# Reordered loads, low parts, gram quarters and last moves in an embedding and interaction kernel

## What was changed

The early loads all go through SyncE's queue, and unit 0's one-hot ids go ahead of its table halves. Unit 0's low part is made in halves, and unit 1's matmuls take the low part of its second table last. The quads move down by about half a unit each, and the dense transposes stand behind unit 1. The parts of the last pick are spread evenly among the first gram's quarters. Two quads of tile 2 go ahead of tile 1's gram. Tile 2's h1 steps and h2 halves stand among the quarters of the last gram, with fewer filler matmuls behind. The sixteen blocks of each half of the last moves are dealt to VectorE (6), ScalarE (5) and GpSimd (5). VectorE takes h2 ahead of the moves of tiles 1 and 2. The orders of ScalarE and VectorE follow.

```diff
...
@@ -255,6 +262,9 @@
 
             sp.dma_start(ids_sb[:, :, :], ids).then_inc(ids_in, 16)
             load_ids_row(0)
+            n = CHUNKS[0] // 2
+            sp.dma_start(first_half(table, 0), picks[:, 0:n, :]).then_inc(half_in, 16)
+            sp.dma_start(first_half(table, 1), picks[:, n:2 * n, :]).then_inc(table_in[0], 16)
             load_ids_row(1)
             for i in UNITS[1]:
                 load_table(i)
@@ -280,6 +290,29 @@
             sp.dma_start(out.rearrange("b o -> o b"), y_all[:, :]).then_inc(out_done, 16)
             sp.wait_ge(out_done, 16)
 
+        MOVES_S, MOVES_V = (2, 3), (0, 1)
+
+        LAST_MOVES = [(s, b) for s in range(QUAD) for b in range(QUAD)]
+        LAST_MOVES_V, LAST_MOVES_S, LAST_MOVES_P = LAST_MOVES[0::3], LAST_MOVES[1::3], LAST_MOVES[2::3]
+
+        def chunk_groups(chunk):
+            return slice(chunk * CHUNK_GROUPS, (chunk + 1) * CHUNK_GROUPS)
+
...
+        def move_blocks(copy, t, s, blocks, groups):
+
+            for b in blocks:
+                last = copy(pairs[SLOT * b:SLOT * (b + 1), t % 2, :, s, groups],
+                            merged[SLOT * s:SLOT * (s + 1), t % 2, b:MERGED:QUAD, groups])
+            return last
+
         @block.gpsimd
         def _(pool):
             nc.gpsimd.iota(row_of[:, :], [[P, max(CHUNKS)]], base=0, channel_multiplier=1).then_inc(row_of_made, 1)
@@ -299,22 +332,14 @@
                             bass.IndirectOffsetOnAxis(ap=ids_sb[:, t, GATHERED[i]:GATHERED[i] + 1].bitcast(u32), axis=0),
                         ).then_inc(gathered[t][q], 16)
 
...
+
+            t = TILES - 1
+            pool.wait_ge(h1_ready, 2 * (t - 1))
+            for chunk in range(GRAM_CHUNKS):
+                pool.wait_ge(merge_made, t * GRAM_CHUNKS + chunk + 1)
+                for s, b in LAST_MOVES_P:
+                    last = move_blocks(nc.gpsimd.tensor_copy, t, s, [b], chunk_groups(chunk))
+            last.then_inc(moved_p, 1)
 
         @block.scalar
         def _(act):
@@ -325,20 +350,11 @@
                 act.wait_ge(table_in[i], 16)
                 nc.scalar.copy(table_of(table_hi, i), table_of(table, i)).then_inc(hi_made, 1)
 
-            def load_first():
-
-                half = CHUNKS[0] // 2
-                act.dma_start(table_of(table, 0)[:, 0:half, :], picks[:, 0:half, :]).then_inc(half_in, 16)
-                act.dma_start(table_of(table, 0)[:, half:, :], picks[:, half:CHUNKS[0], :]).then_inc(table_in[0], 16)
-
             def make_first_hi():
-                half = CHUNKS[0] // 2
                 act.wait_ge(half_in, 16)
-                nc.scalar.copy(table_of(table_hi, 0)[:, 0:half, :],
-                               table_of(table, 0)[:, 0:half, :]).then_inc(half_made, 1)
+                nc.scalar.copy(first_half(table_hi, 0), first_half(table, 0)).then_inc(half_hi_made, 1)
                 act.wait_ge(table_in[0], 16)
-                nc.scalar.copy(table_of(table_hi, 0)[:, half:, :],
-                               table_of(table, 0)[:, half:, :]).then_inc(hi_made, 1)
+                nc.scalar.copy(first_half(table_hi, 1), first_half(table, 1)).then_inc(hi_made, 1)
 
             def make_onehot(j):
                 act.wait_ge(ids_row_in[j], 16)
...
@@ -423,16 +438,15 @@
                     nc.scalar.activation(h1[:, k, :], h1_ps[1][:, k - 2, :], ACT.Relu, bias=b1_sb[:, k:k + 1],
                                          scale=1.0).then_inc(h1_made_s, 1)
 
-            load_first()
             make_first_hi()
             act.wait_ge(row_f_made, 1)
             make_onehot(0)
             make_hi(1)
             make_hi(2)
             make_hi(3)
+            make_onehot(1)
+            take_pick(0)
             make_hi(4)
-            take_pick(0)
-            make_onehot(1)
             take_dense()
             for j in range(2, LAST):
 
@@ -442,11 +456,11 @@
                 make_onehot(j)
                 if j == 2:
                     take_quad(0, 0)
+                if j == 3:
                     take_quad(0, 1)
-                if j == 3:
                     take_quad(0, 2)
+                if j == 4:
                     take_quad(0, 3)
-                if j == 4:
                     take_quad(1, 0)
             make_onehot(LAST)
             take_pick(LAST - 1)
@@ -458,22 +472,22 @@
             base(0, 1)
             take_last(1)
             moves(0)
+            take_quad(2, 0)
+            take_quad(2, 1)
             base(1, 0)
             take_h1(0)
             base(1, 1)
             moves(1)
-            for q in range(NQ):
-                take_quad(2, q)
+            take_quad(2, 2)
+            take_quad(2, 3)
             base(2, 0)
             take_h1(1)
             base(2, 1)
             moves(2)
-            take_quad(3, 0)
-            take_quad(3, 1)
+            for q in range(NQ):
+                take_quad(3, q)
+            base(3, 0)
             take_h1(2)
-            take_quad(3, 2)
-            take_quad(3, 3)
-            base(3, 0)
             moves_of_chunk(3, 0)
             base(3, 1)
             moves_of_chunk(3, 1)
@@ -491,6 +505,14 @@
                 nc.vector.tensor_scalar(onehot[:, q % OH_RING, cols], ids_row[:, a + cols.start:a + cols.stop],
                                         row_of[:, c:c + 1], None, ALU.is_equal).then_inc(onehot_made, 1)
 
+            def make_first_lo():
+                dve.wait_ge(half_hi_made, 1)
+                nc.vector.tensor_tensor(first_half(table_lo, 0), first_half(table, 0),
+                                        first_half(table_hi, 0).bitcast(fp32), ALU.subtract).then_inc(half_lo_made, 1)
+                dve.wait_ge(hi_made, 1)
+                nc.vector.tensor_tensor(first_half(table_lo, 1), first_half(table, 1),
+                                        first_half(table_hi, 1).bitcast(fp32), ALU.subtract).then_inc(lo_made, 1)
+
             def make_lo(i):
                 if UNIT_OF[i] >= 2 and i != UNITS[2][0]:
 
@@ -526,9 +548,8 @@
 
                     dve.wait_ge(h1_ready, 2 * (t - 1))
                 dve.wait_ge(merge_made, t * GRAM_CHUNKS + chunk + 1)
-                for s in range(QUAD):
-                    last = move_blocks(nc.vector.tensor_copy, t, s, MOVES_V,
-                                       slice(chunk * CHUNK_GROUPS, (chunk + 1) * CHUNK_GROUPS))
+                for s, b in LAST_MOVES_V:
+                    last = move_blocks(nc.vector.tensor_copy, t, s, [b], chunk_groups(chunk))
                 if chunk == GRAM_CHUNKS - 1:
                     last.then_inc(moved_v, 1)
 
@@ -561,19 +582,14 @@
 
             dve.wait_ge(row_of_made, 1)
             nc.vector.tensor_copy(row_f[:, :], row_of[:, :]).then_inc(row_f_made, 1)
-            for c in range(6):
+            for c in range(BY_S):
                 make_onehot(0, c)
-            make_lo(0)
-            make_onehot(0, 6)
-            make_onehot(1, 0)
-            make_onehot(1, 1)
+            make_first_lo()
             make_lo(1)
+            for c in range(BY_S):
+                make_onehot(1, c)
             make_lo(2)
-            for c in (2, 3, 4):
-                make_onehot(1, c)
             make_lo(3)
-            for c in (5, 6):
-                make_onehot(1, c)
             make_lo(4)
             for j in range(2, NU):
                 for c in range(UNIT_CHUNKS[j]):
@@ -593,24 +609,24 @@
             merge(1, 0)
             take_h1(0)
             merge(1, 1)
-            moves(1)
             take_h2(0, 0)
             take_h2(0, 1)
+            moves(1)
             take_y(0)
             merge(2, 0)
             take_h1(1)
             merge(2, 1)
-            moves(2)
             take_h2(1, 0)
             take_h2(1, 1)
+            moves(2)
             take_y(1)
+            merge(3, 0)
             take_h1(2)
+            moves_of_chunk(3, 0)
             take_h2(2, 0)
-            merge(3, 0)
-            moves_of_chunk(3, 0)
-            take_h2(2, 1)
             merge(3, 1)
             moves_of_chunk(3, 1)
+            take_h2(2, 1)
             take_y(2)
             take_h1(3)
             take_h2(3, 0)
@@ -629,16 +645,39 @@
 
                 for c in range(CHUNKS[0]):
                     if c == 0:
-                        pe.wait_ge(half_made, 1)
+                        pe.wait_ge(half_hi_made, 1)
                     if c == CHUNKS[0] // 2:
                         pe.wait_ge(hi_made, 1)
                     onehot_there(0, c)
                     nc.tensor.matmul(pick_ps[0][:, 0, :], table_of(table_hi, 0)[:, c, :], onehot[:, c, 0:BATCH],
                                      start=(c == 0), stop=False)
-                pe.wait_ge(lo_made, 1)
                 for c in range(CHUNKS[0]):
+                    if c == 0:
+                        pe.wait_ge(half_lo_made, 1)
+                    if c == CHUNKS[0] // 2:
+                        pe.wait_ge(lo_made, 1)
                     nc.tensor.matmul(pick_ps[0][:, 0, :], table_of(table_lo, 0)[:, c, :], onehot[:, c, 0:BATCH],
```

(105 more changed lines are left out.)

## The computation

```python
e = jnp.stack([tbl_0[ids[:, 0]], ..., tbl_25[ids[:, 25]]], axis=1)      # 512 x 26 x 128
combined = jnp.concatenate([e, r_dense_x[:, None, :]], axis=1)          # 512 x 27 x 128
interact = jnp.einsum('bfd,bgd->bfg', combined, combined)
z = interact[:, TRIU_I, TRIU_J]                                         # 512 x 351
h = jnp.concatenate([z, r_dense_x], axis=1)                             # 512 x 479
h = jnp.maximum(h @ W_top1 + b_top1, 0.0)                               # 479 x 512
h = jnp.maximum(h @ W_top2 + b_top2, 0.0)                               # 512 x 256
y = h @ W_top3                                                          # 256 x 1
```

## The kernel as it stood

| | |
|---|---|
| time, median of 3 runs | 114.48 us |
| profiled execution: time | 115.66 us |
| profiled execution: span | 113.8 us |
| TensorE matmul busy | 99.6 us (87%) |
| VectorE busy | 62.5 us (55%) |
| ScalarE busy | 57.9 us (51%) |
| GpSimd busy | 64.3 us (56%) |
| granted TensorE clock, mean | 0.985 |

### One profiled run, no edit

One profiled execution on the slowest core, in us unless ns is written; L12 is line 12 of the kernel. 1 busy time (PEld: TensorE's weight loads), 2 busy tenths in 40 slices (PEclk: granted clock), 3 DMA queues, 4 the chain that ended last, 5 costly groups with the idle time before them and its releaser, 6 DMA issues.

```text
span 113.8 us, 3609 instructions
## 1 busy us (share of the span) xinstructions
PE 99.6 (87%) x1556; PEld 86.1 (76%) x1556; DVE 62.5 (55%) x137; ACT 57.9 (51%) x108; POOL 64.3 (56%) x67
## 2 busy tenths in 40 slices
PE   4996679999969999999999499978899699588792
PEld 4983468888858888899988399876899499476780
DVE  0069999979969849996021701283026703536132
ACT  3265629799399389792411920277015725435120
POOL 2478877777777777777767776777771000000000
PEclk9999999999999999999999958999999999999999
DMA  2799999997931112992221211221121000000000
GB/s 59 276 409 403 354 386 403 321 410 194 384 90 49 46 46 67 307 336 53 56 52 52 69 52 46 53 68 46 52 63 40 0 0 6 0 6 0 6 0 4
DMA packets 6979, 14.98 MB, mean 132 GB/s; under 512 B 2162, under 2 KB 3186, under 8 KB 6963
## 3 DMA queue, kind: packets, MB, share of 16 engines
q1 hardware_dynamic: 4754, 10.29, 25.2%
q0 software_dynamic: 1920, 3.94, 12.1%
q10 hardware_dynamic: 288, 0.52, 1.6%
HBM read 14.75 MB, written 0.00 MB: 130 GB/s over the span
## 4 chain that ended last, share of the span: by engine, by line
PE 58%; POOL 16%; issue 8%; DMA 8%; DVE 5%; ACT 3%; DVEq 0%; ACTq 0%
POOL rows L297 16%; PE gram L658 14%; PE gram L723 11%; PE h_ps L746 11%; DMA rows<-in_tbl_dram,ids_sb 5%; PE gram L762 5%; PE h_ps L679 4%; PE h_ps L738 4%; PE tr L701 4%; PE gram L679 4%; DMA ids_sb<-in_ids_dram 3%; DVE table L315 2%; ACT table L315 2%; PE gram L769 1%; DVE off L549 1%
## 5 line engine op out<-in xcount | busy, mean ns | idle before, releaser
L297 POOL DMA_INDIRECT rows<-in_tbl_dram,ids_sb x60 | 63.5, 1058 | 20.8 <-issue 18.0
L491 DVE TENSOR_SCALAR onehot<-ids_row,row_of 128x1024 fp32r<-128x1024 int32 (+1 forms) x46 | 28.5, 684 | 5.4 <-DMA ids_row<-in_ids_picked_dram 5.4
L658 PE MATMUL gram<-onehot,table_hi 128*128 128x512 f32 x66 | 26.1, 395 | 0.0
L658 PE MATMUL gram<-onehot,table_lo 128*128 128x512 f32 x66 | 25.8, 390 | 0.0
L326 ACT CAST table_hi<-table 128x1024 fp32r<-128x1024 f32 (+1 forms) x10 | 10.6, 1092 | 10.1 <-DMA table<-in_picks_dram 5.3
L499 DVE TENSOR_TENSOR table_lo<-table,table_hi 128x1024 fp32r<-128x1024 f32 (+1 forms) x11 | 13.6, 1265 | 3.7 <-ACT table_hi L326 3.7
L723 PE MATMUL gram<-xT 128*32 128x27 f32 x1024 | 13.7, 198 | 2.3 <-issue 2.3
L723 PEld LDWEIGHTS gram<-xT 128*32 128x32 f32 x1024 | 11.5, 112 | 4.9 <-issue 2.8
L504 DVE COPY_PREDICATED table<-second_sb,gram 128x192 f32<-128x192 int32 x8 | 2.9, 367 | 21.6 <-ACT table L392 21.6
L746 PE MATMUL h_ps<-table 128*128 128x128 f32 x96 | 13.3, 290 | 1.2 <-ACT table L315 1.2
L658 PEld LDWEIGHTS gram<-onehot,table_lo 128*128 128x128 f32 x66 | 12.4, 188 | 2.5
(11 more groups left out here) (43 smaller groups left out, 110.8 us busy)
## 6 DMA issues: line engine op xcount, KB each, us to landing
table<-in_picks_dram SPq DMA_DIRECT2D x8, 512.0 KB, 6.2
ids_row<-in_ids_picked_dram SPq DMA_DIRECT2D x5, 512.0 KB, 7.0
table<-in_picks_dram SPq DMA_DIRECT2D x2, 640.0 KB, 5.6
table<-in_w_dram SPq DMA_DIRECT2D x1, 1024.0 KB, 5.4
rows<-in_tbl_dram,ids_sb POOLq DMA_INDIRECT x60, 2.6
table<-in_picks_dram ACTq DMA_DIRECT2D x2, 256.0 KB, 3.9
table<-in_w_dram SPq DMA_DIRECT2D x1, 512.0 KB
ids_row<-in_ids_picked_dram SPq DMA_DIRECT2D x1, 256.0 KB, 5.3
```

Source lines behind the costliest of these rows:

```text
L297: nc.gpsimd.indirect_dma_start(rows[:, t % 2, i, :], None, tables[GATHERED[i]], bass.IndirectOffsetOnAxis(ap=ids_sb[:, t, GATHERED[i]:GATH ...
L491: nc.vector.tensor_scalar(onehot[:, q % OH_RING, cols], ids_row[:, a + cols.start:a + cols.stop], row_of[:, c:c + 1], None, ALU.is_equal). ...
L658: last = nc.tensor.matmul(pick_ps[j % 2][:, n, :], table_of(tab, i)[:, c, :], onehot[:, q % OH_RING, n * BATCH:(n + 1) * BATCH], start=(c ...
```

## Timing with the edit

Run time went down by 3.5%.

The changed kernel took 110.64 us (median of 4 runs, 110.18 to 111.86), the kernel before 114.62 us beside it: the ratio is 0.9646, with a 95% interval from 0.9585 to 0.9708, so about 4.1 us less (3.3 to 4.8). The ratio counts the executions in the chip's faster state alone, so it differs a little from that of the medians.

The account below looks back on a forecast made before the run. The prediction took TensorE to bound the kernel where the change acts, so its stream's start and what stands ahead of the last gram count: 114.48 - 2.0 (head) - 3.0 (end) = 109.5 us, range 107.2 to 112.6.

Parts of the forecast that it names:

- that TensorE alone ends the head: Head: TensorE hardly rests from the first picks on, so its earlier stream start counts; 2.0 us kept of about 3.
- that the last moves stay on the path: End: ScalarE's last moves, 1.90 us before, were taken to count, so shortening them to about 1.2 us saves 0.7.
- The forecast for the end: Last tile: 2.2 us of work moved behind the gram, 0.7 issue gap, 0.7 moves, less 0.6 output step; sum 3.0 us.
- GpSimd's share of the last moves: End: ScalarE makes five last moves instead of eight, about 1.2 us for 1.90; saves 0.7 us if GpSimd keeps up.
- Half of the issue gap: End: of the 1.34 us issue gap half was counted as gained, 0.7 us, since issue gaps can move.
- y of tile 2 between the last h1 steps: End: tile 2's output step now stands between the last h1 steps and costs 0.6 us.
- The head: From the early loads through unit 1 and the later quads: an earlier TensorE stream, 2.0 us kept of about 3.
- the gather waits: Head: each later quad one unit deeper should remove the wait for a gather, 0.9 us of TensorE's time.
- The strongest objection: Late tables 5 and 6 delay units 2 and 3 by 3 us, GpSimd's moves cost 0.5 us each: 115.3 us; slower 0.05.
- the work moved behind the gram: End: a dense step (1.16 us) and half of h2 (1.06 us) go behind the last gram quarters, 2.2 us.

## Afterwards

### Why the prediction was right, and which terms were off

The time was forecast at 109.5 us, 107.2 to 112.6; it is 110.64. The direction held, and so did the main mechanism at the end; the gain is about 1 us smaller than forecast, and two steps of the working did not hold: that TensorE alone ends the head, and that the last moves stay on the path.

- **Main cause: the order of the last tile.** Tile 2's h1 steps and h2 halves went in among the last gram's quarters, so that half of h2 and the next dense step run while the last merge and moves are under way. This order alone took the kernel to 112.88 us, ratio 0.983, 2.0 us of the 4.1. From the end of tile 2's gram to the end of the span the traces show 27.3 and 28.1 us in the old order and 24.7 to 25.3 in the new, 2.7 us less. Before, TensorE had nothing left behind the last gram but y and 1.60 us of fillers, and then still waited 1.16 us for the last moves, so the fillers themselves cost nothing; now useful work, a gap of 1.39 us and 0.61 us of fillers stand there, and no wait for the moves. The forecast for the end was 3.0 us in sum.
- **GpSimd's share of the last moves: forecast 0.7 us, worth nothing that shows.** This step failed: the forecast kept ScalarE's moves (1.90 us) on the path after the useful work had been put beside them. With the last moves on two engines the changed kernel took 111.51 us, ratio 0.974 (0.9642 to 0.9839), which by itself cannot tell 0.7 us from nothing; the traces can. With GpSimd the moves end at 99.12 us and TensorE reaches the last h1 steps at 100.47; with the moves on two engines they end at 99.45 and TensorE gets there at 100.35. The shortest last stretch of all, 24.7 us, is that of the last tile's order alone, which has no GpSimd in it. But TensorE comes so late because an issue gap of 1.39 and 1.50 us stands behind the last gram in these two traces. Its own work from there to the h1 steps takes 2.3 us (98.14 to 100.47); merge and moves take 2.4 us with GpSimd (96.75 to 99.12) and 2.9 without (96.52 to 99.45). With six fillers put in far ahead, which moved the gap into the gram, TensorE waited 0.22 us for the moves even with GpSimd's share, and without it they would have ended about 0.6 us later (an estimate from ScalarE's 1.90 us).
- **Half of the issue gap: forecast 0.7 us.** The kernel before had a gap of 1.34 us ahead of the dense step and one of 0.43 us further on, 1.77 us in the last stretch; with the head alone changed these were 1.62 and 0.70 us. Each of the six kernels with the new order has one gap there, of 0.60 to 1.50 us: about 1.0 us less in the mean. The forecast gave no reason for taking half, so that it comes near is luck. Six fillers put in far ahead moved the gaps by exactly twelve matmuls: they lie at places of the instruction stream, and which work stands there depends on the order.
- **y of tile 2 between the last h1 steps: forecast 0.6 us lost.** From the first of the last h1 steps to the end of the span it is 7.9 us before (113.8 - 105.92) and 8.5 after (109.0 - 100.47): 0.6 us, as forecast.
- **The head: forecast 2.0 us, found 1.5.** With the head's changes alone the kernel took 113.33 us, ratio 0.9864, and in the traces the last unit's picks start at 48.4 us in the mean instead of 49.9. The forecast took TensorE's stream as the one thing that ends the head, and the gather waits as removed. In the changed kernel the chain of waits up to the last unit is one of gathers: one that GpSimd issued at 41.73 us lands at 47.77, and TensorE, which had waited 0.20 us, goes on at once; all five traces with the new head show this wait (0.20 to 0.56 us). Further ahead, unit 1 was forecast to start at 12.4 us and started at 13.24, because its first one-hot row stands on VectorE behind the low part (made by 12.4), which the sum left out, and in unit 2 TensorE waited 0.78 us for VectorE, as the forecast warned. Without these two waits TensorE would only have waited longer for that gather, unless the gather had landed sooner too, which no run tests.
- **The middle** (even parts, early quads), for which the sum had no term: with it undone the changed kernel took 111.79 us, ratio 0.9689 beside 0.9646. About 0.5 us by the ratios and 0.5 by the traces, both within their spread, so it stays open.
- **The strongest objection**, late tables and GpSimd moves of 0.5 us each (115.3 us): GpSimd's moves took 222 ns each in the mean, and VectorE's lag stalled TensorE in unit 2 for no more than the 0.78 us above.

In sum, the traces show 1.5 us in the head and 2.7 at the end, 4.2 us beside the measured 4.1 (3.3 to 4.8), where the forecast had 2.0 and 3.0. At the end GpSimd's 0.7 us fell out. Of the rest, about 1.0 us goes with the smaller gaps (forecast 0.7) and 0.6 is lost to y (as forecast), which leaves 2.3 for the work moved behind the gram (forecast 2.2); this split is rough, since a gap now overlaps with the moves.

### What to carry to other kernels

When work is put into a wait, ask again which engine ends last there, and by how much: a saving on the engine that used to end last is then worth only what it still ends later. Here a gap on TensorE decided that, so look at where such a gap stands before calling a saving worthless. A stage that starts earlier on one engine can meet the next limit at its end, as the head met GpSimd's gathers. A chain of cast, low part and first one-hot row has to be summed to its last link before a start is forecast from it. Here the gain in the head passed through the later stages, and could be added to the gain at the end.

### What the runs showed of the hardware

- **Issue gaps lie at fixed places of TensorE's instruction stream.** In the traces of before, after and the five kernels that put back or take a part of the change, a gap follows the 33rd matmul of tile 2's second gram quarter, 0.29 to 1.45 us long; 24 more instructions ahead of it moved it to the 21st. Between the changed kernel's two gaps lie 31 + 8 + 64 + 8 + 17 = 128 matmuls with a weight load each: 256 instructions. The Trainium skill, Advanced Engine Details and Errata, section ISA Cache, gives a cache line of 16 KB as 256 instructions; the distance in this trace agrees. Not every such place shows a gap: 128 matmuls behind the second of these gaps there is none. What TensorE lacks in them no view shows. The profile's name for the releaser can be wrong at such a gap: 1.39 us were put down to a merge that the waiting matmul does not need.
- **The granted clock can fall after a short rest of TensorE.** The windows view of TensorE in the profile of before (busy us, granted clock, DMA share, GB/s):

```profile
60.00:63.00 3.00, 3.00 (x151) 1.00 0.25 68
63.00:66.00 3.00, 1.41 (x34) 0.92 0.18 46
66.00:69.00 3.00, 3.00 (x74) 0.51 0.19 51
69.00:72.00 3.00, 3.00 (x140) 1.00 0.27 68
```

  After an issue gap of 1.59 us at 63.25 the granted clock fell to half, the lower of the two levels (1.2 GHz), and came back. Gaps of 1.45 us in the changed kernel and 1.62 us with the head alone changed were followed by no fall, so what else it takes is not shown. The work from tile 0's dense step through its first h1 step and the gram quarters around it took 5.25 us there (65.09 to 70.34) and 3.83 us with the head alone changed (62.34 to 66.17), at full clock: 1.4 us. In whole executions this does not show: with the last tile's order alone, those with a mean clock of 0.985 took 112.69 and 113.04 us, those at full clock 112.85 and 112.92. The Trainium skill, TensorE: Matmul & The Clock Gate, Part 1: The HAM clock gate, describes the throttled state as the default that activity releases; the fall after a rest agrees.
- **GpSimd keeps up with the others on small strided copies.** Five blocks of 32 x 48 took 1.26 us on GpSimd and 1.19 us on ScalarE, six took 1.33 us on VectorE, all at the same time.
